# Folding the unrotated half of the query, its output weights and the gated residual into one 256x256 matrix in a fused attention and feed-forward block

**Trace summary.** How to read it: one execution, slowest core, us unless ns; L and a number is a source line. 1 busy time by engine, 2 the same in 40 slices (tenths; PEclk the granted TensorE clock), 3 DMA queues, 4 the chain that set the end, 5 groups by cost and what they waited for, 6 DMA issues and landing times.

```text
span 93.2 us, 1407 instructions
## 1 busy us (share of the span) xinstructions
PE 84.6 (91%) x461; PEld 70.9 (76%) x461; DVE 73.2 (79%) x183; ACT 50.1 (54%) x97; POOL 27.0 (29%) x39
## 2 busy tenths in 40 slices
PE   3969829999999998997999999999999999999960
PEld 3749428798888885684977979998888888999950
DVE  4057699907999889999974387995999999998660
ACT  2200827657999995954854044087997557710000
POOL 3021793330391616761343300056500000000000
PEclk9998555599999999999999999999999999999999
DMA  1699999999300000000000000000000000002341
GB/s 42 151 346 386 380 392 387 406 402 353 107 7 0 0 0 4 0 0 0 7 0 0 0 0 0 0 0 0 0 0 7 0 0 4 0 0 113 120 165 60
DMA packets 5307, 8.95 MB, mean 96 GB/s; under 512 B 818, under 2 KB 2738, under 8 KB 5300
## 3 DMA queue, kind: packets, MB, share of 16 engines
q1 hardware_dynamic: 4720, 8.78, 26.3%
q10 hardware_dynamic: 580, 0.07, 0.5%
HBM read 7.81 MB, written 1.05 MB: 95 GB/s over the span
## 4 chain that ended last, share of the span: by engine, by line
PE 58%; DVE 23%; DMA 7%; issue 3%; POOL 3%; ACT 1%; SPq 1%; DVEq 0%; POOLq 0%
PE bank L960 22%; PE bank L927 7%; DMA x<-x_in 7%; PE bank L1002 6%; PE bank L1009 5%; PE bank L783 5%; PE bank L923 5%; PE bank L775 4%; DVE xn L426 3%; DVE kv L526 2%; DVE ssq_min L520 2%; PE bank L916 2%; DVE ks L512 2%; DVE kv_sum L541 1%; DVE gate_size L447 1%
## 5 line engine op out<-in xcount | busy, mean ns | idle before, releaser
L960 PE MATMUL bank<-hm_hi,w12q 128*128 128x512 f32 (+1 forms) x52 | 14.8, 366 | 0.0
L960 PE MATMUL bank<-hm_lo,w12q 128*128 128x512 f32 (+1 forms) x52 | 14.4, 359 | 0.0
L281 ACT ACTIVATE hm<-bank,mod,scale 128x256 f32<-128x256 f32 x16 | 8.1, 561 | 8.2 <-PE bank L775 4.8
L686 POOL TENSOR_TENSOR rstd<-var_eps,minus_half 128x2 f32<-128x2 f32 x8 | 5.6, 698 | 21.9 <-DVE neg_mean L418 21.9
L1002 PE MATMUL bank<-w3q,hid_hi 128*128 128x256 f32 x48 | 10.7, 283 | 0.0
L960 PEld LDWEIGHTS bank<-hm_lo,w12q 128*128 128x128 f32 x52 | 9.2, 188 | 1.6
L960 PEld LDWEIGHTS bank<-hm_hi,w12q 128*128 128x128 f32 x52 | 9.0, 188 | 1.4
L1009 PE MATMUL bank<-w3q,hid_lo 128*128 128x256 f32 x40 | 9.9, 283 | 0.0
L386 ACT ACTIVATE sig<-bank 128x512 f32<-128x512 f32 (+1 forms) x12 | 7.1, 593 | 5.1 <-PE bank L960 5.1
L411 DVE BATCH_NORM_STATS2 stats<-x 128x6 f32<-128x256 f32 x16 | 6.0, 416 | 3.6 <-DMA x<-x_in 3.5
L1002 PEld LDWEIGHTS bank<-w3q,hid_hi 128*128 128x128 f32 x48 | 8.7, 192 | 0.0
(11 more groups left out here) (107 smaller groups left out, 185.7 us busy)
## 6 DMA issues: line engine op xcount, KB each, us to landing
w<-w_t SPq DMA_DIRECT2D x2, 704.0 KB, 10.9
wm<-wmod SPq DMA_DIRECT2D x1, 768.0 KB, 12.3
out<-x SPq DMA_DIRECT2D x3, 256.0 KB, 2.1
w<-w_t SPq DMA_DIRECT2D x1, 640.0 KB, 12.0
x<-x_in SPq DMA_DIRECT2D x2, 256.0 KB, 5.5
wm<-wmod SPq DMA_DIRECT2D x1, 512.0 KB, 5.5
w_in<-w_in_t SPq DMA_DIRECT2D x1, 512.0 KB, 7.5
x<-x_in SPq DMA_DIRECT2D x1, 512.0 KB, 8.4
```

What stands on the lines that cost most here:

```text
L281: nc.scalar.activation(hm[:, k, pair_cols(i)], turn_bank[layer][i][:, k * 2 * P:(k + 1) * 2 * P], ACT.Identity, bias=mod[:, shift_c, k:k + ...
L960: last = nc.tensor.matmul(up_bank[n % 3][m][:, cs], w12q[:, k, c0[m]:c0[m] + P], t[:, k, h * N + cs.start:h * N + cs.stop], start=(i == 0 ...
```

**Starting point.**

- time, median of 3 runs: 94.31 us (94.10 to 94.64)
- the profiled execution's own time: 95.11 us
- span of its profile: 93.2 us
- TensorE matmuls (PE) busy: 84.6 us (91%)
- VectorE (DVE) busy: 73.2 us (79%)
- ScalarE (ACT) busy: 50.1 us (54%)
- GpSimd (POOL) busy: 27.0 us (29%)
- mean granted TensorE clock: 0.945

**Reference program.**

```python
def attn(X, W_in, b_in, W_out, b_out):            # X: (1, 1024, 256)
    QKV = einsum('bsd,ed->bse', X, W_in) + b_in
    Q, K, V = split(QKV, 3, axis=-1)
    Q, K = rope(Q, 128), rope(K, 128)             # the first 128 of 256 features are rotated
    A = sum(feature_map(K) * V, axis=-2)          # one row of 256 for all tokens
    Y = A[:, None, :] * Q
    return einsum('bsd,ed->bse', Y, W_out) + b_out + X

mod = (silu(c) @ wmod).reshape(1, 6, 1, -1)
sa, ca, ga, sb, cb, gb = (mod[:, i] for i in range(6))
ga = (2 * (ga >= 0) - 1) * maximum(abs(ga), 0.25) # gb likewise
h = layernorm(x) * (1 + ca) + sa
x = x + ga * attn(h, W_in, b_in, W_out, b_out)
h = layernorm(x) * (1 + cb) + sb
x = x + gb * ffn(h, w1, w2, w3)                   # ternary weights, 704 hidden units
```

**Modification.** With F = `gate_at` + W_qp^T `wa`[pass half], where W_qp holds the rows of the input weights that make the unrotated half of the query, the gated residual and that half of the query are one product, `hm` F. F is added up in a PSUM bank: two products of the identity with `gate_at`, and four of `wqp` (newly loaded, untransposed) with `wa`[1]. ScalarE and VectorE split F into `fold_hi` and `fold_lo`, and `y_fold` applies it by three products of parts. The bias row becomes `bo` and the query's bias in that half, both through the same matrices, on TensorE. The rotated half still goes through `q` and `wa`[0] in float32 (`y_rot`). The query's products for the unrotated half, their copies on ScalarE (`q_pass`) and one `spread` are gone; VectorE's `g2_r` subtraction and one `quantise` come later in its queue.

```diff
-        w_in = early_sb("w_in", [P, KC, 3 * D])
+        w_in = early_sb("w_in", [P, KC, 2 * D + ROT])
+        wqp = early_sb("wqp", [P, D])
+        fold_hi = early_sb("fold_hi", [P, KC, D], F32R)
+        fold_lo = early_sb("fold_lo", [P, KC, D], F32R)
...
+            sp.dma_start(wqp[:, :], w_qp).then_inc(wqp_loaded, 16)
...
             q_cross(0)
             signs(1)
-            q_pass(0)
             q_cross(1)
-            q_pass(1)
-            spread_rows(3, misc[:, GB_ROW:GB_ROW + D], 3)
+            act.wait_ge(folded, 1)
+            nc.scalar.activation(fold_hi[:, :, :].rearrange("p k n -> p (k n)"), fold_bank[:, :], ACT.Identity
+                                 ).then_inc(fold_hi_ready, 1)
+            act.wait_ge(row_folded, 1)
+            nc.scalar.activation(g2_r[:, :], row_bank[0:33, 0:D], ACT.Identity).then_inc(g2_hi_ready, 1)
+            spread_rows(2, misc[:, GB_ROW:GB_ROW + D], 1)
...
             norm_guard(2)
-            dve.wait_ge(g2_hi_ready, 1)
-            dve.wait_ge(rows_ready, 1)
-            nc.vector.tensor_tensor(g2_r[32:33, :], rows[32:33, 1, :], g2_r[32:33, :].bitcast(F32), ALU.subtract
-                                    ).then_inc(g2_lo_ready, 1)
...
-            for k in range(KC):
-                nc.vector.scalar_tensor_tensor(wa[:, k, :], w_out[:, k, :], a[:, k:k + 1], rows[:, 2, :],
+            for k in (1, 0):
+                nc.vector.scalar_tensor_tensor(wa[:, k, :], w_out[:, k, :], a[:, k:k + 1], rows[:, 0, :],
                                                ALU.mult, ALU.mult).then_inc(wa_ready, 1)
-            quantise(0, 1, 2)
             q_cos(1)
             q_sin(1)
+            dve.wait_ge(fold_hi_ready, 1)
+            nc.vector.tensor_tensor(fold_lo[:, :, :].rearrange("p k n -> p (k n)"), fold_bank[:, :],
+                                    fold_hi[:, :, :].rearrange("p k n -> p (k n)").bitcast(F32), ALU.subtract
+                                    ).then_inc(fold_lo_ready, 1)
+            dve.wait_ge(g2_hi_ready, 1)
+            nc.vector.tensor_tensor(g2_r[32:33, :], row_bank[32:33, 0:D], g2_r[32:33, :].bitcast(F32), ALU.subtract
+                                    ).then_inc(g2_lo_ready, 1)
+            quantise(0, 1, 2)
             quantise(1, 0, 1)
...
-            q_part(0, 0, q_rot_done)
+            q_part(0)
             pe.wait_ge(mod_b_ready, 3)
             gamma(1)
-            pe.wait_ge(rows_ready, 2)
-            q_part(0, 1, q_pass_done)
+            pe.wait_ge(rows_ready, 1)
+            pe.wait_ge(gate_at_ready, KC)
+            pe.wait_ge(bcol_loaded, 32)
             pe.wait_ge(kv_in_ready, 6)
-            q_part(1, 0, q_rot_done)
+            for k in range(KC):
+                at = k * D + k * P
+                nc.tensor.matmul(fold_bank[:, at:at + P], ident[:, :], gate_at[:, k, :], start=(k == 0), stop=False)
+            for k in range(KC):
+                nc.tensor.matmul(row_bank[0:33, k * P:(k + 1) * P], bo[:, k:k + 1].to_broadcast([P, 33]),
+                                 gate_at[:, k, :], start=(k == 0), stop=False)
+            q_part(1)
             a_columns()
-            q_part(1, 1, q_pass_done)
             pe.wait_ge(gate_ready, 2)
             pe.wait_ge(thr_ready, 2)
-            spread(misc[:, GB_ROW:GB_ROW + D], 3).then_inc(rows_spread, 1)
+            spread(misc[:, GB_ROW:GB_ROW + D], 1).then_inc(rows_spread, 1)
+
+            def fold():
+                pe.wait_ge(wqp_loaded, 16)
+                pe.wait_ge(wa_ready, 1)
+                for k in range(KC):
+                    for m in range(KC):
+                        at = k * D + m * P
+                        last = nc.tensor.matmul(fold_bank[:, at:at + P], wqp[:, k * P:(k + 1) * P],
+                                                wa[:, 1, m * P:(m + 1) * P], start=False, stop=(k == m == KC - 1))
+                last.then_inc(folded, 1)
+                nc.tensor.matmul(row_bank[0:33, 0:D], bq[:, 1:2].to_broadcast([P, 33]), wa[:, 1, :],
+                                 start=False, stop=True).then_inc(row_folded, 1)
+
+            def y_rot(i):
...
+                for e in range(2):
+                    t = 2 * i + e
+                    nc.tensor.matmul(y_bank[i][:, e * D:(e + 1) * D], q[:, t * P:(t + 1) * P], wa[:, 0, :],
+                                     start=(e == 0), stop=False)
+
+            def y_fold(i, *tiles):
+                for e in tiles:
+                    t = 2 * i + e
+                    for h, f in ((hm_hi, fold_hi), (hm_lo, fold_hi), (hm_hi, fold_lo)):
+                        if f is fold_lo and i == 0:
+                            pe.wait_ge(fold_lo_ready, 1)
+                        for k in range(KC):
+                            nc.tensor.matmul(y_bank[i][:, e * D:(e + 1) * D], h[:, k, t * P:(t + 1) * P], f[:, k, :],
+                                             start=False, stop=False)
+                if 1 in tiles:
+                    pe.wait_ge(selector_set, 2)
+                    pe.wait_ge(g2_lo_ready, 1)
+                    nc.tensor.matmul(y_bank[i][:, :], two_rows[:, :], g2_r[:, :].unsqueeze(1).to_broadcast([33, 2, D]),
+                                     start=False, stop=True).then_inc(y_done, 1)
...
-            for i in range(3):
-                y_pair(i, 0, 1)
-            pe.wait_ge(rows_ready, 3)
+            fold()
+            y_rot(0)
+            y_rot(1)
+            pe.wait_ge(fold_hi_ready, 1)
+            y_fold(0, 0, 1)
+            y_rot(2)
+            y_fold(1, 0, 1)
+            y_rot(3)
+            y_fold(2, 0, 1)
+            pe.wait_ge(rows_ready, 2)
             gamma(2)
             turn(1, 0)
-            y_pair(3, 0)
+            y_fold(3, 0)
             pe.wait_ge(x1_ready, 1)
             turn(1, 1)
-            y_pair(3, 1)
+            y_fold(3, 1)
```

More of the change, by code:

```diff
@@ L47, with adaln_block @@
 SA, CA, GA, SB, CB, GB = range(6)
-def adaln_block(nc, x_in, w_in_t, b_in, b_q_cols, w_out_t, b_out_cols, w1_t, w2_t, w3_t, c_cols, wmod,
+def adaln_block(nc, x_in, w_in_t, w_qp, b_in, b_q_cols, w_out_t, b_out_cols, w1_t, w2_t, w3_t, c_cols, wmod,
                 cos_tok, sin_tok, cos_feat, sin_feat, ident_in, out):
@@ L88, in adaln_block @@
         gate_size = sb("gate_size", [P, 2, KC])
-        rows_src = sb("rows_src", [P, 4, KC])
-        shift = sb("shift", [P, KC])
-        rows = sb("rows", [P, 4, D])
+        rows_src = sb("rows_src", [P, 2, KC])
+        rows = sb("rows", [P, 2, D])
         gate_at = sb("gate_at", [P, KC, P])
@@ L113, in adaln_block @@
         w3q = sb("w3q", [P, HC, D], F32R)
-        w_in = early_sb("w_in", [P, KC, 3 * D])
-        w_hi = early_sb("w_hi", [P, KC, 3 * D], F32R)
-        w_lo = early_sb("w_lo", [P, KC, 3 * D], F32R)
+        w_in = early_sb("w_in", [P, KC, 2 * D + ROT])
+        w_hi = early_sb("w_hi", [P, KC, 2 * D + ROT], F32R)
+        w_lo = early_sb("w_lo", [P, KC, 2 * D + ROT], F32R)
         w_out = early_sb("w_out", [P, KC, D])
+        wqp = early_sb("wqp", [P, D])
         wm = early_sb("wm", [P, KC, 6 * D])
@@ L139, in adaln_block @@
         wa = early_sb("wa", [P, KC, D])
+        fold_hi = early_sb("fold_hi", [P, KC, D], F32R)
+        fold_lo = early_sb("fold_lo", [P, KC, D], F32R)
         qc = early_sb("qc", [P, 2, N])
         qx = early_sb("qx", [P, 2, N])
-        q = early_sb("q", [P, KC, S])
+        q = early_sb("q", [P, S])
         early.close()
@@ L155, in adaln_block @@
         kv_bank = [bank[(4, 5, 0, 1)[t % 4]] for t in range(TILES)]
-        q_bank = [(bank[2], bank[3]), (bank[4], bank[5])]
+        q_bank = [bank[2], bank[4]]
+        fold_bank, row_bank = bank[3], bank[5]
         y_bank = [bank[0], bank[1], bank[6], bank[2]]
@@ L166, in adaln_block @@
         wm_a_loaded, wm_ga_loaded, wm_b_loaded = sem("wm_a_loaded"), sem("wm_ga_loaded"), sem("wm_b_loaded")
-        w_kv_loaded, w_q_loaded, w_out_loaded = sem("w_kv_loaded"), sem("w_q_loaded"), sem("w_out_loaded")
+        w_kv_loaded, w_q_loaded, w_out_loaded, wqp_loaded = (
+            sem("w_kv_loaded"), sem("w_q_loaded"), sem("w_out_loaded"), sem("wqp_loaded"))
         ropek_loaded, ropeq_loaded = [sem("cosk_loaded"), sem("sink_loaded")], [sem("cosq_loaded"), sem("sinq_loaded")]
@@ L177, in adaln_block @@
             sem("mod_summed"), sem("mod_a_ready"), sem("mod_ga_ready"), sem("mod_b_ready"))
-        gate_parts, gate_sized, gate_ready, shift_ready, rows_src_ready = (
-            sem("gate_parts"), sem("gate_sized"), sem("gate_ready"), sem("shift_ready"), sem("rows_src_ready"))
+        gate_parts, gate_sized, gate_ready = sem("gate_parts"), sem("gate_sized"), sem("gate_ready")
         rows_spread, rows_ready = sem("rows_spread"), sem("rows_ready")
@@ L195, in adaln_block @@
         a_summed, a_ready, wa_ready = sem("a_summed"), sem("a_ready"), sem("wa_ready")
-        q_rot_done, q_pass_done, q_crossed, qc_ready, qs_ready, q_rot_ready, q_pass_ready = (
```

(85 more changed lines are left out.)

**After the run.** New time over old: 1.0107, so slower.

The changed kernel takes 95.47 us (median; 95.03 to 95.83), beside 94.27 us before: a ratio of 1.0107, 95% interval 1.0068 to 1.0146. It is slower by 1.2 us by the medians and 1.0 us by the ratio, where 1.2 us less was forecast. The profiled execution has a span of 93.6 us; TensorE is busy for 83.1 us, VectorE for 72.7 us, ScalarE for 49.3 us and GpSimd for 26.7 us.

What follows compares the result with a forecast made beforehand. VectorE was taken to set the pace up to 43.6 us, then TensorE without a break to the feed-forward. Start 0.85 plus stage 0.8 minus format changes 0.4 made about 1.2 us sooner: 93.2 us, range 92.3 to 95.0.

Steps and rivals of the forecast that it cites:

- free work in slack: TensorE ahead of the fold: the second half of the query leaves a stretch with slack, so its removal counts for nothing.
- the way to the other side: TensorE at half clock through fold, row and one pair's products with q: costs 2.4 us, giving 95.6 us; slower 0.18.
- its likeliest case: Whole kernel: about 1.2 us sooner, 93.2 us; chance of faster 0.62.
- a subtraction taken out of VectorE's queue: VectorE ahead of wa: the subtraction for g2_r leaves the queue, 0.41 us sooner.
- half of wa: VectorE's wa: the fold needs only one of two products, so TensorE may start 0.44 us sooner, half of 0.88 us.
- the order behind the fold: Behind the fold: its splits fit beside the first products with q, and the feed-forward should move with its start.
- The residual's share: TensorE behind wa: four residual blocks of each kind, 0.64 and 0.44 us, go, 4.3 us less.
- the half of the products with q that went: TensorE behind wa: half of the products with q go, eight times 0.435 us, 3.5 us less.
- The products with the folded matrix: TensorE behind wa: 48 added matmuls of 256 columns in the fast format at 0.114 us, 5.5 us more.
- the row: TensorE behind wa: the added row takes 0.43 us.
- the fold: TensorE behind wa: four added matmuls of 128 columns, priced as two blocks of the residual, 1.1 us.
- changes of format: TensorE's stage behind wa: a few more changes of matmul format cost perhaps 0.4 us.

**Why the prediction was wrong.**

**The main cause: TensorE's clock.** The forecast took TensorE's products for the unrotated half of the query to be free work in slack, and their removal to be worth nothing. They had kept the granted clock up. Without them TensorE had one-column matmuls and waits ahead of the fold, the granted clock fell to 0.50, and the fold and its row took 2.05 and 0.99 us instead of 1.13 and 0.55 us. Ten matmuls of 128x512 on constants in that stretch held the clock at 1.00 and brought the kernel from 95.47 us to 93.84 us, from a ratio of 1.0107 to one of 0.9943. In the other direction, the kernel before lost 2.0 us by the ratio (1.0215; medians 96.53 and 94.07 us) when only these twelve products were taken out of it. The forecast had named this as the way to the other side, at 2.4 us, and left it out of its likeliest case; in the trace it costs 0.92 + 0.44 + 0.08 us (the fold, its row, the first products with q), 1.44 us, less than forecast because the granted clock was back at 1.00 from 45 us on, during those products.

The Trainium skill says on the page "TensorE: Matmul & The Clock Gate", section "What's actually happening", that a throttled clock is the default and activity releases it. The traces agree, with its two levels 0.50 and 1.00. By that page the removed products were activity, a reason to give the fall of the clock more weight; that their removal brings it about is what the runs show.

**The start was sooner than forecast, and for another reason.** The forecast had 0.85 us, from a subtraction taken out of VectorE's queue (0.41 us) and half of wa (0.44 us). Counted from the same VectorE instruction, the stage begins 1.25 us sooner (18.86 us for 20.11 us). Most of it, 0.71 us, lies where the query weights are split, now half as wide, which the forecast did not count: GpSimd's part took 0.79 us for 1.69 us, and the VectorE product beside it 0.97 us for 1.53 us. The subtraction's place in the queue gave 0.68 us, but 0.47 us of that was lost again behind it, where VectorE now waits 0.66 us for GpSimd's inverse norm (2.10 us for 0.93 us); the half of wa gave 0.32 us. So the two counted terms came to 0.53 us, and that the start was sooner all the same was luck.

**The feed-forward did not move with its stage.** The forecast took the order behind the fold to fit as it was. With shorter work between them, TensorE came to the last turn of the second norm (its transposes of xn) 0.58 us before VectorE had made xn: ahead of it VectorE waited 1.55 us for TensorE's column sum for the third threshold of the ternary weights and did a quantise of 0.95 us. With that sum one pair sooner in TensorE's queue the stage fell from 15.41 to 14.80 us and the kernel from 93.84 to 93.28 us.

**The stage itself saved nothing.** Forecast was 7.8 us less and 7.0 + 0.4 us more, 0.4 us shorter. At full clock and without the wait the stage took 14.80 us, beside 14.51 us before: 0.3 us longer. The residual's share went as forecast (4.3 us). The mis-sized term is the half of the products with q that went: 2.9 us, not 3.5 us. What stays of them takes 1.06 us for four records in each of the last two pairs, behind matmuls of the faster format, where four took 0.87 us behind plain float32; in the kernel before, a residual block took 0.64 us behind the bias row in the faster format and 0.44 us behind plain float32. The products with the folded matrix took 5.6 us (5.5 us forecast), the row 0.55 us (0.43 us), the fold 1.13 us (1.1 us); the column sum, now also behind the faster format, 0.62 us for 0.43 us. What the products with q and the column sum took above the forecast, 0.6 and 0.2 us, is more than the 0.4 us that it had put aside for changes of format.

**The account.** Start -1.25 us, clock +1.44 us, wait for xn and its order +0.65 us (what the other three leave of the total; moving the column sum gave back 0.61 us of it), the stage's own length +0.29 us: 1.13 us later at the feed-forward, by the traces. The feed-forward itself takes 0.24 us longer in the changed kernel's trace, which no run explains; measured were 1.0 us by the ratio and 1.2 us by the medians. With clock and order mended the kernel takes 93.28 us, close to the 93.2 us of the forecast (whose sum, 1.25 us off 94.31 us, gives 93.1 us), but by another sum: the gain is the earlier start, and the stage saves nothing.

**What to carry to other kernels.**

Work that TensorE does in slack ahead of a dense stage may be what holds its clock: before taking it out, look at what is left in that stretch, and price the stage behind it at the lower level too. Price a matmul by a row that has the same neighbours, since here a block in plain float32 took longer behind one in the faster format (1.06 for 0.87 us). When a stage is rearranged, look for small sums in its queue on which another engine's chain hangs, and move them with it.

**What the runs showed of the hardware that was not expected.**

A busy TensorE in the records is no sign that its clock holds: with six matmuls on constants in the stretch the records show it busy for 2.00 of 2.00 us in 38 to 40 us and again in 40 to 42 us, and the clock still fell (0.60 in the second stretch).

GpSimd's inverse norm of the third pair took 0.93 us before and 2.10 us in all six kernels with the fold that were traced, and VectorE waited 0.66 us for it; in the kernel before without the twelve products, which keeps the old VectorE queue, all of them took 0.94 us or less. Timelines, before (the first line) and after:

```profile
35.68 0.93 POOL L722 TENSOR_TENSOR rnorm<-ssq_min,minus_half 128x2 f32<-128x2 f32 x1
33.98 2.10 POOL L719 TENSOR_TENSOR rnorm<-ssq_min,minus_half 128x2 f32<-128x2 f32 x1
36.31 1.16 DVE L536 SCALAR_TENSOR_TENSOR kv_sum<-kv,rnorm,kv_sum 128x256 f32<-128x256 f32 x2 [0.66 <-POOL rnorm L719]
```

It runs beside VectorE's queue that lost the bias subtraction there. In every trace a VectorE instruction on 128x2 elements also takes about 1.25 us beside GpSimd's sum for q of about the same length; in the kernel before, the same instruction took 0.16 us at 21.56 us, with GpSimd idle. The Trainium skill, page "SBUF — State Buffer", section "Who interferes with whom", has an exclusive lock on a port pair that the two engines share; these durations fit it, but no run here tested it.
